# Holographic memory in pairs of chunks, one operand fewer in its output product, and a new order of work on every engine

## What was changed

Three things change together.

1. Of the four products of a chunk, the two of the positional part are added on GpSimd (`memory_sum`, in place), and the output product reads that sum: two operands for each half of a chunk in place of three.
2. Chunks go in pairs. Of an odd chunk the values come into `pb_k` instead of `pb_v`; the tables (sine, absolute value, cosine) of both chunks of the first pair stand one after the other on ScalarE; the absolute value is written over `frac` instead of over `turn`; the helpers of VectorE are split so that each product, scan and sum is placed by itself.
3. Every `step` has a new order. The projections of `nx` use `hp` and the second half of `pa` instead of `pb_k` and `pb_v`. The mean and the centring of the third norm stand at the end of a step instead of at the start of the next. The fourth norm and the mixing network stand among the later experts instead of ahead of them.

```diff
+            def memory_sum(b, c):          # GpSimd
+                need(pool, "pr1", b, c + 1)
+                need(pool, "pr2", b, c + 1)
+                pool.tensor_tensor(prod[:, c % 2, 0, :], prod[:, c % 2, 0, :], prod[:, c % 2, 1, :],
+                                   ALU.add).then_inc(S["sum12"], 1)
...
             def memory_wo(b, c):           # TensorE
-                for n, s in ((0, "pr1"), (1, "pr2"), (2, "sum34")):
+                for n, s in ((0, "sum12"), (2, "sum34")):
...
             def phase_values(b, c):
-                if c:
+                if c % 2:
+                    need(pe, "frac", b, c + 1)
+                elif c:
                     need(pe, "pr2", b, c)
+                else:
+                    need(pe, "xo", b, 0)
+                bank = (pb_v, pb_k)[c % 2]
...
             def time_values(b, c):
-                need(pe, "val", b, c + 1)
+                if c % 2:
+                    need(pe, "in1", b, c)
+                    need(pe, "in2", b, c)
+                else:
+                    need(pe, "val", b, c + 1)
...
             def head_5(nx):
-                    last = mm(pb_k[:, n * L:(n + 1) * L], lhsT=wqk[:, n, :, :]...
+                    last = mm(hp[:, n * L:(n + 1) * L], lhsT=wqk[:, n, :, :]...
+            def head_6(nx):
+                need(pe, "norm2", nx, 0)
-                    last = mm(pb_v[:, n * D:(n + 1) * D], lhsT=hta...
+                    last = mm(pa[:, L + n * D:L + (n + 1) * D], lhsT=hta...
```

More of the change, by code:

```diff
@@ L398, in step @@
                     head_1(nx)
+                if on_b:
+                    memory_sum(b, 2)
+                if on_x:
                     rest_q(nx)
+                    rest_q_2(nx)
+                if on_b:
+                    memory_sum(b, 3)
+                if on_a:
+                    expert_pair(a, 0)
+                    expert_pair(a, 1)
+                    expert_pair(a, 2)
+                    expert_pair(a, 3)
+                    expert_pair(a, 4)
+                    expert_pair(a, 5)
+                    expert_pair(a, 6)
                 if on_b:
                     deviation(b, "4", vepsb, rstdb)
-                if on_x:
-                    rest_q_2(nx)
                 if on_a:
-                    for n in range(E // 2):
-                        expert_pair(a, n)
+                    expert_pair(a, 7)
             run(pool, head, step)
@@ L531, in scores @@
                     need(pe, "s_max", b, n - 1)
+                if n == 2:
+                    need(pe, "k_sb", b, 1)
                 for j in range(4):
@@ L614, in broadcast @@
                     need(pe, "lg", b, 1)
+                    if nx is not None:
+                        need(pe, "q_sb", nx, 1)
+                        need(pe, "k_sb", nx, 1)
                 if n == 1:
@@ L635, in gate_up, with down_bias @@
                 last.then_inc(S["gu_ps"], 1)
-            def down_bias(b):
+            def down_bias(b, nx):
                 need(pe, "norm2", b, 1)
                 need(pe, "sctf", b, 1)
+                if nx is not None:
+                    need(pe, "v_sb", nx, NT)
                 mm(pa[:, 0:L], lhsT=dbias[0:E, :], rhs=sct[:, :], start=True, stop=False, skip_group_check=True)
@@ L694, in sums_1 @@
                 need(pe, "in1", b, c + 1)
-                need(pe, "frac", b, c + 1)
+                if c % 2:
+                    need(pe, "pr1", b, c)
+                else:
+                    need(pe, "val", b, c + 2)
                 running_sums(b, c, 0, pb_k)
             def sums_2(b, c):
-                need(pe, "in2", b, c + 1)
+                if c % 2:
+                    need(pe, "in2", b, c + 1)
+                    need(pe, "pr2", b, c)
+                else:
+                    need(pe, "in1", b, c + 2)
+                    need(pe, "in2", b, c + 2)
                 running_sums(b, c, 1, pb_v)
@@ L722, in mix_1, with mix_2 @@
                    skip_group_check=True).then_inc(S["rk_ps"], 1)
-            def mix_2(b, nx):
+            def mix_2(b):
                 need(pe, "ksq", b, 1)
-                if nx is not None:
-                    need(pe, "v_sb", nx, NT)
                 need(pe, "pr2", b, CC)
@@ L762, in step @@
                     scores(a, 2)
+                    scores(a, 3)
                 if on_b:
@@ L771, in step @@
                     scores(a, 5)
+                    scores(a, 6)
+                    scores(a, 7)
                 if on_b:
                     phase_values(b, 0)
+                    phases(b, 1)
                 if on_a:
-                    scores(a, 6)
+                    turn_max(a)
                 if on_b:
                     time_values(b, 0)
+                    phase_values(b, 1)
                 if on_a:
[L779 to L784, removed]
+                    scores_t(a, 0)
+                    scores_t(a, 1)
+                if not on_b:
                     turn_rotors(0)
@@ L861, in step @@
                 if on_x:
-                    head_4(nx)
+                    head_3(nx)
+                if on_b:
+                    time_values(b, 3)
                 if on_a:
                     router(a)
+                if on_x:
+                    head_4(nx)
                 if on_b:
-                    time_values(b, 3)
-                    memory_wo(b, 2)
-                    sums_1(b, 3)
+                    sums_2(b, 2)
+                    sums_1(b, 2)
+                if on_x:
+                    head_5(nx)
+                if on_b:
+                    sums_1(b, 3)
+                if on_a:
+                    turn_scores(a)
+                    broadcast(a, 0, nx)
+                if on_x:
+                    head_6(nx)
+                if on_a:
+                    broadcast(a, 1, nx)
+                    broadcast(a, 2, nx)
+                if on_b:
                     sums_2(b, 3)
                 if on_a:
[L871 to L888, removed]
+                    broadcast(a, 3, nx)
                     gate_up(a, 0)
-                if on_a:
                     gate_up(a, 1)
                 if on_b:
-                    mix_1(b, nx)
+                    memory_wo(b, 2)
                 if on_a:
@@ L897, in step @@
                 if on_b:
-                    mix_2(b, nx)
+                    memory_wo(b, 3)
                 if on_a:
[L900 to L904, removed]
+                    gate_up(a, 4)
+                    down_bias(a, nx)
+                    gate_up(a, 5)
+                    down_pair(a, 0)
+                if on_b:
+                    mean(b, "4", x3[:, :], "x3", pb, ())
+                if on_a:
+                    down_pair(a, 1)
+                    gate_up(a, 6)
+                    gate_up(a, 7)
+                    down_pair(a, 2)
+                if on_b:
+                    variance(b, "4", pb, sqb)
+                    deviation(b, "4", pb, rstdb)
+                if on_a:
+                    down_pair(a, 3)
                     down_pair(a, 4)
                     down_pair(a, 5)
+                if on_a and on_x:
+                    scores(nx, 0)
+                if on_b:
+                    mix_1(b)
+                if on_a:
                     down_pair(a, 6)
+                if on_b:
+                    mix_2(b)
+                if on_a:
                     down_pair(a, 7)
[L909 to L914, removed]
-                    mix_3(b)
+                if on_b:
+                    mix_3(b)
+                if not on_b:
+                    pe.wait_ge(*upto("dve", "wk_s"))
+                if on_a:
+                    mean(a, "3", x2[:, :], "x2", pb, (("norm4", a, 0),))
+                if on_a and on_x:
+                    scores(nx, 1)
             run(pe, head, step)
@@ L1122, in step @@
                 if on_b:
-                    head_b(b)
+                    square(b, "3", centb, sqb)
+                    modulate(b, "3", centb, hb[:, 1:L + 1], mod_b, 6)
                     phase(b, 0)
                     tables(b, 0)
+                    value(b, 0)
+                    phase(b, 1)
                 if on_a:
                     copy_max(a)
+                if on_b:
+                    tables(b, 1)
+                    value(b, 1)
+                if on_a:
                     exps(a, 0)
@@ L1130, in step @@
                     exps(a, 2)
-                if on_b:
-                    phase(b, 1)
-                if on_a:
                     exps(a, 3)
-                if on_b:
-                    tables(b, 1)
-                if on_a:
                     exps(a, 4)
+                    exps(a, 5)
                     copy_values(a, 0)
-                    for n in range(5, ST):
-                        exps(a, n)
+                    exps(a, 6)
+                    exps(a, 7)
                 if on_b:
@@ L1149, in step @@
                     attn_tail(a)
+                    attn_tail_2(a)
+                if on_b:
+                    phase(b, 3)
```

(131 more changed lines are left out.)

232 lines of the change are left out of this document (108 added, 124 removed).

## The program it belongs to

```python
h = _layernorm(x) * (1 + ca) + sa;  x = x + ga * attention(h)
h = _layernorm(x) * (1 + cb) + sb;  x = x + gb * experts(h)
# layer 1, with its own modulations; the memory, 1024 = 16 heads x 64 columns:
k = exp(1j * 10 * (h @ Wk));  v = h @ Wv;  rotors = exp(1j * t * freqs)
out_pos   = real(cumsum(v * rotors)    * conj(rotors)) / sqrt(t)
out_assoc = real(cumsum(v * conj(shift(k))) * k)       / sqrt(t)
x = x + ga * ((out_pos * g_pos + out_assoc * g_assoc) @ Wo)
h = _layernorm(x) * (1 + cb) + sb
x = x + gb * sigmoid(xr @ W_r) * (relu(xk @ W_k)**2 @ W_v)
```

## The kernel as it stood

| | before |
|---|---|
| device time, median of 3 runs | 1931.99 us (1931.31 to 1933.45) |
| the profiled execution, its time | 1931.05 us |
| its span in the profile | 1929.3 us |
| TensorE granted clock, mean | 0.883 of full speed |
| ScalarE busy | 921.9 us (48%) |
| GpSimd busy | 313.8 us (16%) |

### Its profile

The page is one execution under the profiler, slowest core; times in us unless marked ns, Lnnn a source line. Parts: engine busy times, 40 slices in busy tenths (PEclk is TensorE's granted clock), DMA queues, the critical chain, the costliest instruction groups (busy, mean ns, idle before and its releaser), DMA issues.

```text
span 1929.3 us, 24111 instructions
## 1 busy us (share of the span) xinstructions
PE 1552.5 (80%) x7786; PEld 1167.5 (61%) x7786; DVE 1280.2 (66%) x2340; ACT 921.9 (48%) x1476; POOL 313.8 (16%) x261
## 2 busy tenths in 40 slices
PE   3688888788887888888788887788888888887776
PEld 2466656566565666656566665666656666565565
DVE  7566665866667676665866667676665866667666
ACT  1455554444554445444454545445544454544442
POOL 5030301203021120301203021020201203021020
PEclk9889888897988979888898888989888898888988
DMA  6030301102020030200202020030300203011000
GB/s 157 1 28 1 31 2 14 17 0 30 1 24 6 1 29 1 30 1 9 22 0 30 1 19 11 0 30 1 30 1 7 23 0 30 1 15 13 1 3 3
DMA packets 54664, 29.95 MB, mean 16 GB/s; under 512 B 3741, under 2 KB 53610, under 8 KB 54634
## 3 DMA queue, kind: packets, MB, share of 16 engines
q1 hardware_dynamic: 53968, 29.46, 13.4%
q10 hardware_dynamic: 666, 0.11, 0.0%
HBM read 8.20 MB, written 2.10 MB: 5 GB/s over the span
## 4 chain that ended last, share of the span: by engine, by line
PE 43%; issue 22%; DVE 20%; ACT 10%; POOL 4%; DVEq 0%; ACTq 0%; POOLq 0%; DMA 0%
PE ring L633 6%; PE pb L708 4%; PE pb_k L663 4%; DVE gsc L1444 3%; PE pb_v L672 3%; DVE th L1450 3%; DVE prod L1505 3%; PE pa L570 3%; PE pb_k L687 2%; PE ring L557 2%; PE ring L534 2%; PE pb_v L680 2%; PE ring L620 2%; ACT prob L995 2%; PE pb L489 2%
## 5 line engine op out<-in xcount | busy, mean ns | idle before, releaser
L633 PE MATMUL ring<-ht,wgu 128*128 128x256 f32 x1024 | 271.9, 420 | 0.5
L633 PEld LDWEIGHTS ring<-ht,wgu 128*128 128x128 f32 x1024 | 215.3, 213 | 48.1 <-issue 9.8
L376 POOL TENSOR_TENSOR prob<-gsc,sc_all 128x512 f32<-128x512 f32 x128 | 191.5, 1496 | 248.2 <-DVE gsc L1444 124.5
L708 PE MATMUL pb<-prod,wo 128*128 128x256 f32 x768 | 192.9, 402 | 47.2 <-DVE prod L1489 42.4
L645 PE MATMUL pa<-prob,wdown 128*128 128x256 f32 x512 | 166.3, 465 | 59.2 <-DVE prob L1456 58.5
L708 PEld LDWEIGHTS pb<-prod,wo 128*128 128x128 f32 x768 | 151.9, 202 | 74.7 <-DVE prod L1489 45.1
L1378 DVE TENSOR_REDUCE smax<-ring 128x4 f32<-128x1024 f32 x128 | 154.9, 1222 | 49.1 <-PE ring L534 48.4
L995 ACT ACTIVATE prob<-ring 128x1024 f32<-128x1024 f32 x128 | 129.4, 1024 | 113.2 <-PE ring L557 113.0
L645 PEld LDWEIGHTS pa<-prob,wdown 128*128 128x128 f32 x512 | 113.1, 231 | 101.5 <-DVE prob L1456 83.5
L1444 DVE TENSOR_SCALAR gsc<-ring,gub_t 128x256 f32<-128x256 f32 x256 | 111.6, 477 | 94.9 <-PE ring L633 94.9
L1505 DVE TENSOR_TENSOR_SCAN prod<-keep,prod 128x512 f32<-128x512 f32 x128 | 149.3, 1208 | 0.0
(11 more groups left out here) (265 smaller groups left out, 2873.2 us busy)
## 6 DMA issues: line engine op xcount, KB each, us to landing
q_rows<-qk_part SPq DMA_DIRECT2D x144, 64.0 KB
k_rows<-qk_part SPq DMA_DIRECT2D x144, 64.0 KB
x_in<-in_L_attn_x_dram SPq DMA_DIRECT2D x16, 128.0 KB, 2.5
sc_all<-_L_ffn_gate_up_proj_dram SPq DMA_DIRECT2D x1, 2048.0 KB, 13.0
out_dram<-xo SPq DMA_DIRECT2D x16, 128.0 KB, 3.2
prob<-in_L_wmod_dram SPq DMA_DIRECT2D x2, 384.0 KB, 4.6
wo<-in_L_attn_Wo_dram SPq DMA_DIRECT2D x1, 512.0 KB, 4.6
wk<-in_L_attn_Wk_dram SPq DMA_DIRECT2D x1, 512.0 KB, 5.4
```

The source lines that it names most:

```text
L376: pool.tensor_tensor(gsx[:, n % 2, :], gsc[:, n % NG, :], sca, ALU.mult).then_inc(S["gsc"], 1)
L633: last = mm(ring[:, n % 2, g * 512 + j * L:g * 512 + (j + 1) * L], lhsT=wgu[:, 2 * n + j, g, :], rhs=ht[:, :], start=True, stop=True, skip ...
L708: last = mm(pb[:, 0:L], lhsT=wo[:, n // 2, 2 * c + j, :], rhs=prod[:, c % 2, n, j * L:(j + 1) * L], start=(c == 0 and n == 0 and j == 0), ...
```

## Measured

Faster: a run takes 16.5% less time than it did.

| | before | after |
|---|---|---|
| device time, median of 4 runs (lowest to highest) | 1931.65 us (1929.3 to 1933.45) | 1613.58 us (1611.97 to 1614.57) |
| ratio, 95% interval | | 0.8353 (0.8339 to 0.8368) |
| span in the profile | 1929.3 us | 1612.6 us |
| TensorE busy, and idle (span less busy) | 1552.5, 376.8 us | 1398.4, 214.2 us |
| TensorE granted clock, mean | 0.883 | 0.922 |

The change saves 318 us, over three times the 98 us that were forecast. The span falls by 316.7 us: TensorE idles 162.6 us less and is busy 154.1 us less.

The account below looks back on a forecast made before the run. Mid-run, TensorE was taken as the bound, busy 80%, its idle time mostly waiting in fixed order for VectorE or ScalarE. Removed product (39 us) and shorter waits (59 us) sum to -98 us: 1834 us, range 1770 to 1915 us.

Parts of the forecast that it names:

- Of the 198 us of waits about 30% goes: TensorE's four named waits for VectorE or ScalarE, about 198 us over the span, were to shrink by 59 us.
- The removed product counts for some 60% (39 us): Memory's output product takes two operands, not three: 64 us less TensorE work, 39 us of it counted as saved.
- it has the room: GpSimd, at 16% of the span for its present additions of that kind, was said to have room for 64 more.
- The function switches: On ScalarE, one pair of 1.28 us switches fewer per batch, 38 us in all, counted within the waits that go.
- Nothing is saved on VectorE: VectorE, busy 66%, was to save nothing and still set the pace of the maxima and the experts.
- The feared other side: Scores waiting for maxima and pairs holding both banks: 3 us net new waits per batch, about 1980 us; slower had 18%.

## Afterwards

### Why the prediction was right in its direction and wrong in its size

**The direction, and its reason, were right.** The forecast was 1834 us (1770 to 1915), with 78% on faster, because TensorE waited in a fixed order for VectorE and ScalarE and would stand further behind them. The kernel went from 1931.65 to 1613.58 us. The main cause is the new order with its freed banks: with all of it and without the addition on GpSimd the kernel takes 1625.61 us, 306 of the 318 us. In the profiles of that kernel and the one before, TensorE idles 185 us less (376.8 to 191.8) and is busy 109 us less.

**"Of the 198 us of waits about 30% goes": the step that failed.** Four waits of TensorE (for the experts' products, the output product, the variances of two norms and the split maxima) were put at 198 us, and 59 us of that were to go. Nearly all of it went. The rows of the whole run (us in total, times, longest), before and then after:

```profile
PE pa L645 <- DVE prob L1456: 58.5, 51, 2.4
PE pb L708 <- DVE prod L1489: 42.4, 16, 3.0
PE pb L482 <- ACT hb L957: 41.7, 32, 1.4
PE ring L542 <- DVE mpart L1391: 40.1, 16, 2.5
```

```profile
PE pb L500 <- ACT hb L1006: 9.8, 17, 1.0
...
PE pa L671 <- DVE prob L1527: 4.1, 12, 0.9
PE ring L563 <- DVE mpart L1462: 3.6, 2, 2.5
...
PE pb L748 <- POOL prod L366: 3.0, 1, 3.0
```

The four were 182.7 us and are 20.5 us. TensorE's idle time as a whole fell by 162.6 us (376.8 to 214.2), as much as these four rows; its other waits shrank and grew by about as much as one another. So the rows were well chosen, and the discount to 30% was wrong; it had no row behind it. Whether a wait goes or only moves depends on what TensorE meets next in its fixed order, and on who holds the bank that it needs. Three runs show it:

- With only the second half of each step in the new order (output products and fourth norm among the experts) the kernel takes 1911.97 us. The wait for the experts' products goes from 58.5 to 5.5 us, yet TensorE's idle time falls by 7 us only: the next sequence's projections now wait 4.12 us per step until VectorE has emptied the last chunk's banks, and the experts stand behind them.
- The same with the projections of the next sequence in other banks, and so earlier in the order, takes 1810.22 us. The way from the turned routing scores to the first expert product shrinks from 11.9 us (1116.95 to 1128.80) to 5.2 us: 6.6 us per step, about 100 us over 15 steps, against 102 us measured.
- The new first half (pairs, tables, banks, all but the second half) takes 1793.5 us alone. On top of the kernel of 1810.22 us, what it adds beyond those banks is 184.6 us (1625.61).

**The term that was left out: the clock.** The forecast held the duration of a record fixed, without a reason. With as many TensorE records as before (7786; new order, no addition on GpSimd) the busy time is 1443.3 us against 1552.5 us: 109 us, larger than the whole forecast. By the clock records of the two traces, the time that TensorE is busy at the lower level, 1.2 GHz, fell from 415 to 212 us; as the upper level would halve those 203 us, an estimate of 102 us of the 109 us is the clock. The stretches of a step show where: before, the granted clock was 0.75 among the scores, 0.80 between routing and experts, 0.90 in the experts; after, it is 1.00 in all but the scores (0.72), so most of a step runs at the full 2.4 GHz and the low readings mix it with 1.2 GHz. It fell behind waits of TensorE and rose again while it was kept busy. Two output products of the same step before, from the timeline of TensorE (start, us, what, idle before and releaser), show the price:

```profile
1119.51 2.75 PE L708 MATMUL pb<-prod,wo 128*128 128x256 f32 x12
...
1128.33 4.46 PE L708 MATMUL pb<-prod,wo 128*128 128x256 f32 x12 [3.01 <-DVE prod L1489]
```

The same twelve records take 2.75 us at a granted clock of 1.00, and 4.46 us at a mean granted clock of 0.62, right behind a wait of 3.01 us. The Trainium skill, "TensorE: Matmul & The Clock Gate", section "What's actually happening", says that "the default state is throttled, and activity releases the throttle"; the stretches agree (1.00 in three of four, and 0.72 among the scores, where TensorE still idles most). An idle gap can so cost twice: itself, and the slow records behind it. Not each gap does: in the same step the clock stayed at 1.00 behind waits of 1.44 and 1.57 us (at 1091.31 and 1102.95 us).

**"The removed product counts for some 60% (39 us)": wrong.** A third of the output product's records did go, 68.5 us of that group's busy time (part of it by the faster clock). But the addition that replaces them is worth 12 us in the new order, and in the old order it costs 58 us: alone, it took the kernel to 1989.76 us. There the output product stood right behind it and waited 88.7 us for GpSimd (42.4 us before for VectorE), and VectorE's product beside it went from 685 to 1490 ns. With the new first half and the old second half it cost 47 us (1840.62 against 1793.5). The new second half puts two of the four output products among the experts, well behind their sums: TensorE's wait for GpSimd there is 3.0 us in the whole run, where it was 31.5 us with the new first half alone and 88.7 us in the old order. So the addition pays where its result is not waited for. The forecast had "it has the room" from GpSimd's busy share; the share says nothing of who waits for it.

**The function switches: right in count, their effect not split.** Two switches of 1.28 us fewer per sequence, 38 us on ScalarE, were forecast as a part of the waits that go; 92 became 62, 30 x 1.283 = 38.5 us. From the groups of ScalarE, first before, then after (line, records, busy us, mean ns, idle before):

```profile
L1080 ACT ACT_TABLE_LOAD x46 | 59.0, 1283 | 0.8
L995 ACT ACT_TABLE_LOAD x31 | 39.8, 1283 | 0.5
L1022 ACT ACT_TABLE_LOAD x15 | 19.2, 1283 | 0.3
```

```profile
L1132 ACT ACT_TABLE_LOAD x31 | 39.8, 1283 | 12.9 <-DVE frac L1553 12.6
L1044 ACT ACT_TABLE_LOAD x16 | 20.5, 1283 | 0.3
L1073 ACT ACT_TABLE_LOAD x15 | 19.2, 1283 | 19.7 <-DVE lsh L1483 19.7
```

The Trainium skill, "ScalarE: Activation LUTs", section "Table sets: the hidden batching unit", tells to batch calls by set; the change does so, and the trace shows 30 loads fewer, of 1283 ns each. But with the second chunk's tables moved back among the exponentials, and nothing else, the kernel takes 1745.33 us, 132 us more: VectorE waits up to 8.3 us for the late cosine, and TensorE 78.2 us for VectorE. How much of the 132 us is switches and how much lateness no run splits.

**"Nothing is saved on VectorE": nearly right.** It is busy 36.1 us less, 1244.1 against 1280.2 us.

**The feared other side** (scores that wait for the maxima, pairs that hold both banks, 3 us per batch) came only in small: TensorE waits 5.1 us in 500 us for the maxima, about 1 us per step.

**What stays open** is how the 184.6 us of the first half beyond the projections' banks divide between the pairs, the placing of the scans and products on VectorE, and the early third norm; only the tables were moved by themselves.

### What to carry to other kernels

In a pipeline with one fixed order per engine, do not discount a listed wait by a guessed share. Ask what would end it in the new order, and what late operand the engine meets next: here four listed waits went almost whole, but with one half of the new order alone the waiting moved to the next operand (7 us less idle time). Then add what the clock loses behind a wait: in the new order without the addition, 185 us less idle time brought 109 us of shorter busy time with it. Look for the one bank or buffer that ties a stage to the slowest reader of another; a new order of work was worth 20 us until that bank was freed, and 121 us with it. Work given to an idle engine pays only where nobody waits for its result: the same addition changed the time by +58, +47 and -12 us in three orders, with 88.7, 31.5 and 3.0 us of waiting for it.

### What was not expected of the hardware

A VectorE product of two SBUF operands took 1490 ns instead of 685 ns (means of 64) when it ran beside the GpSimd addition. One pair of them in the old order with the addition and nothing else, first from the timeline of GpSimd, then of VectorE (start, us, what):

```profile
1160.41 1.57 POOL L367 TENSOR_TENSOR prod<-prod 128x512 f32<-128x512 f32 x1 [13.59 <-DVE prod L1501]
```

```profile
1160.19 0.68 DVE L1525 TENSOR_TENSOR prod<-prod,cos_t 128x512 f32<-128x512 f32 x1
1160.79 1.75 DVE L1525 TENSOR_TENSOR prod<-prod,sin_t 128x512 f32<-128x512 f32 x1
```

The VectorE product ends at 1162.54 us, 0.56 us after the addition (1161.98 us): it seems to start its work when the other is done, rather than to share. The Trainium skill, "SBUF — State Buffer", section "SBUF: two separate sides", calls the port pair that the two engines share an exclusive lock, which a VectorE operation with two SBUF inputs takes against a GpSimd operation that reads SBUF; these rows agree.

The trace of the kernel before had the same already, among the experts: a VectorE product took 1.78 us beside a GpSimd product, and 0.69 us without one. From its timeline:

```profile
1050.37 1.26 POOL L376 TENSOR_TENSOR prob<-gsc,sc_all 128x512 f32<-128x512 f32 x1 [0.63 <-DVE th L1450]
1050.39 1.78 DVE L1456 SCALAR_TENSOR_TENSOR prob<-prob,th 128x512 f32<-128x512 f32 x1
...
1052.88 0.69 DVE L1456 SCALAR_TENSOR_TENSOR prob<-prob,th 128x512 f32<-128x512 f32 x1
```

So GpSimd's new work could have been expected to slow VectorE.
